# Projecting q and k chunks of two neighbouring batches in one pass, by way of a staging room and DRAM

### What does this kernel compute?

```python
# hidden_states (32, 256, 640), encoder_hidden_states (32, 256, 1024)
text, ip_h = encoder_hidden_states[:, :248], encoder_hidden_states[:, 248:]
q = split_heads(hidden_states @ w_q, 20)          # w_q (640, 640)
k, v = (split_heads(text @ w, 20) for w in (w_k, w_v))          # (1024, 640)
k_ip, v_ip = (split_heads(ip_h @ w, 20) for w in (w_k_ip, w_v_ip))
out = merge_heads(sdpa(q, k, v)) + merge_heads(sdpa(q, k_ip, v_ip, mask=ip_mask(bbox)))
return out @ w_out + b_out + hidden_states
```

### What does the change do?

For batches 1 to 29, two of the five q items and two of the five k items are computed for the batch and the one after it in one go: the moving operand takes both batches' columns (512 for q, 496 for k), in one bank of PSUM. Odd batches do so for chunks 3 and 4, even ones for chunks 1 and 2, so that each inner batch finds two chunks done by its predecessor. The half that belongs to the next batch is split into one room, `stash`, stored to DRAM (`qk_dram`), and loaded from there into `stacked` when its time comes. The lags of attention behind the projections grow by three steps or so; `stacked` is filled at a fixed step rather than when a k item ends; x and the context of the next batch are loaded and split earlier; v has three half rooms in turn; the share of projections in each step is dealt out by a rule (`dealt`) over a list of items, which has a v item between the two paired k items. VectorE splits items that end in the second half of a step during the next step. The masks lie in DRAM and are loaded for each batch.

```diff
-    WORK = [
-        ([("q", 0, 0, 5)], [("k", 0, 0, 8)]),
...
+    STACKS_LAG, SCORES_LAG, SHIFTS_LAG, PROBS_LAG, VALUES_LAG = 4, 7, 9, 10, 11
+    BURSTS = {0: (0,), 1: (), 2: (1, 2), 3: (), 4: (3, 4)}
...
+    def paired(b, kind, n):
+
+        return kind != "v" and 0 < b < B - 2 and n in ((3, 4) if b % 2 else (1, 2))
+
+    def own(b, c):
+
+        return b < 2 or c == 0 or b == B - 1 or c in ((3, 4) if b % 2 else (1, 2))
...
+    EVEN, ODD, FIRST = 1.08, 0.92, (0.85, 1.35)
+
+    def attention_columns(b, n):
+
+        if b == 0:
+            return HC * (S + 30) if n >= SCORES_LAG else 0
+        chunk = (n - VALUES_LAG) % UNITS
+        burst = BURSTS[chunk // 2] if chunk % 2 == 0 else ()
+        return HC * (S + 30) + (2 * HC * (S + 30) if n % 2 == PROBS_LAG % 2 else 0) + (
+            2 * HC * S * len(burst) + 700 * bool(burst))
+
+    def dealt(b, items):
+
+        def cost(kind, n):
+            width = {"q": S, "k": TEXT, "v": HALF}[kind]
+            return 3 * ((2 * width if paired(b, kind, n) else width) + 30)
+
+        total = sum(cost(*item) * BLOCKS[item[0]] for item in items)
+        mean = (total + sum(attention_columns(b, n) for n in range(STEPS))) / STEPS
+        edges = [0]
+        for n in range(STEPS):
+            share = (FIRST[n >= SCORES_LAG] if b == 0 else EVEN if n % 2 == PROBS_LAG % 2 else ODD)
+            room = mean * share - attention_columns(b, n)
+            edges += [edges[-1] + room / 2, edges[-1] + room]
+        halves, spent = [[] for _ in range(2 * STEPS)], 0
+        for kind, n in items:
+            for block in range(BLOCKS[kind]):
+                middle = spent + cost(kind, n) / 2
+                half = halves[max(at for at in range(2 * STEPS) if at == 0 or edges[at] <= middle)]
+                spent += cost(kind, n)
+                if half and half[-1][:2] == (kind, n):
+                    half[-1] = (kind, n, half[-1][2], block + 1)
+                else:
+                    half.append((kind, n, block, block + 1))
+        return [(halves[2 * n], halves[2 * n + 1]) for n in range(STEPS)]
...
+        m, n = (3, 4) if b % 2 else (1, 2)
+        return [("q", 0), ("k", 0), ("v", 0), ("q", m), ("v", 1), ("q", n), ("k", m), ("v", 2), ("k", n), ("v", 3)]
+
+    WORKS = [dealt(b, items_of(b)) for b in range(B)]
...
-    SCORES_LAG, SHIFTS_LAG, PROBS_LAG, VALUES_LAG = 4, 6, 7, 8
...
+        return [[("x", 1, b + 1)], [("x", 2, b + 1)], [("c", 0, b + 1), ("c", 1, b + 1)], [("c", 2, b + 1),
+                ("c", 3, b + 1)], [], [], [], [], [], after]
...
+    qk_dram = nc.dram_tensor("qk_dram", (4, CHUNKS, P, 4, S), F32, kind="Internal").ap()
...
+        V_HALVES = 3
+        v = sb("v", [P, V_HALVES, QB, HALF])
...
+        stash = sb("stash", [P, 2, S], F32R)
+        mask = sb("mask", [P, 2, QB, IP])
...
+                        if b < B - 2 and s == (8 if first(b) else 7):
+                            sp.wait_ge(acc_full, item_number(b, [item for item in order(b) if item[0] == "q"][-1]) + 1)
+                            load_x(b + 2)
...
+                            sp.wait_ge(acc_full, item_number(b, ("k", 4)) + 1)
                             load_residual(0)
-                        for kind, c in ends(b)[s][0] + ends(b)[s][1] if cur else []:
-                            if kind != "k":
-                                continue
-
-                            slot = stack_slot(turn, c)
-                            sp.wait_ge(kip_copied, chunk_number(b, c) + 1)
-                            if started(QB * (chunk_number(b, c) - STACKS + 1)):
-                                sp.wait_ge(scoresT_done, QB * (chunk_number(b, c) - STACKS + 1))
+                        got = chunk_at(b, turn, s, STACKS_LAG, prev, cur)
+                        ready = [got] if got and chunk_number(got[0], got[2]) >= STACKS else []
+                        if first(b):
+                            ready += [(b, turn, c) for kind, c in ends(b)[s][0] + ends(b)[s][1] if kind == "k" and c < STACKS]
+                        for cb, ct, c in ready:
+                            g, slot = chunk_number(cb, c), stack_slot(ct, c)
+                            if own(cb, c):
+                                sp.wait_ge(kip_copied, OWN_K[cb, c])
+                                parts = qk[:, QK_SLOT[cb, c], :, :].bitcast(F32)
+                            else:
+                                sp.wait_ge(stash_saved[(cb - 1) % 2], stash_period(cb - 1) + 16 * 4)
+                                parts = qk_dram[cb % 4, c]
+                            if g >= STACKS:
+                                sp.wait_ge(scoresT_done, QB * (g - STACKS + 1))
                             for t, (q_part, k_part) in enumerate(PAIRS):
                                 k_part += 2
                                 sp.dma_start(stacked[DH * t:DH * (t + 1), slot, :, :, :].bitcast(F32),
-                                             qk[:, slot, q_part:k_part + 1:k_part - q_part, :].bitcast(F32)
-                                             ).then_inc(stack_in[slot], 16)
+                                             parts[:, q_part:k_part + 1:k_part - q_part, :]).then_inc(stack_in[slot], 16)
+                        for kind, c in ends(b)[s][0] + ends(b)[s][1] if cur else []:
+                            if paired(b, kind, c):
+                                at = 0 if kind == "q" else 2
+                                sp.wait_ge(stash_ready, STASHED[b, kind, c] + 1)
+                                sp.dma_start(qk_dram[(b + 1) % 4, c, :, at:at + 2, :], stash[:, :, :].bitcast(F32)).then_inc(
+                                    stash_saved[b % 2], 16)
...
+            def hi_of(b, item, after):
 
                 kind, n = item
-                slot, at = stack_slot(turn, n), 0 if kind == "q" else 2
-                width = S if kind == "q" else TEXT
-                return [qk[:, slot, at + part, 0:width] for part in range(2)], width
+                width, at = (S, 0) if kind == "q" else (TEXT, 2)
+                if after:
+                    return [stash[:, part, 0:width] for part in range(2)]
+                return [qk[:, QK_SLOT[b, n], at + part, 0:width] for part in range(2)]
+
+            def columns_of(b, item, after):
+
+                kind, n = item
+                width, slot = (S, b % 2) if kind == "q" else (TEXT, (b + 1) % 2)
+                if not paired(b, kind, n):
+                    return acc[:, bank(b, item), 0:width]
+                slot = 1 - slot if after else slot
+                return acc[:, bank(b, item), slot * width:(slot + 1) * width]
...
+                    scale = SCALE if kind == "q" else 1.0
                     act.wait_ge(acc_full, item_number(b, item) + 1)
-                    if not first(b) or c >= QK_SLOTS:
-                        slot = stack_slot(turn, c)
-                        act.wait_ge(stack_in[slot], stack_count(b, turn, c) - 16 * len(PAIRS))
-                    nc.scalar.activation(hi, acc[:, bank(b, turn, item), 0:width], ACT.Copy,
-                                         scale=SCALE if kind == "q" else 1.0).then_inc(hi_done, 1)
+                    if paired(b, kind, c):
+                        number = STASHED[b, kind, c]
+                        if number % 4:
+                            act.wait_ge(stash_saved[b % 2], stash_period(b) + 16 * (number % 4))
+                        elif number:
+                            act.wait_ge(stash_saved[(b - 1) % 2], stash_period(b - 1) + 16 * 4)
+                        nc.scalar.activation(hi_of(b, item, True)[0], columns_of(b, item, True), ACT.Copy, scale=scale) \
+                            .then_inc(hi_done, 1)
+                    if kind == "q" and QK_BEFORE[b, c]:
+                        before = QK_BEFORE[b, c]
+                        act.wait_ge(stack_in[chunk_number(*before) % STACKS], 16 * len(PAIRS) * (
+                            chunk_number(*before) // STACKS + 1))
+                    nc.scalar.activation(hi_of(b, item, False)[0], columns_of(b, item, False), ACT.Copy, scale=scale) \
+                        .then_inc(hi_done, 1)
...
+                    def lo_of(after):
+                        (hi, lo), source = hi_of(b, item, after), columns_of(b, item, after)
+                        dve.wait_ge(hi_done, HI_NUMBER[b, kind, n])
+                        if kind == "q":
+                            return nc.vector.scalar_tensor_tensor(lo, source, SCALE, hi.bitcast(F32), ALU.mult, ALU.subtract)
+                        return nc.vector.tensor_tensor(lo, source, hi.bitcast(F32), ALU.subtract)
+
+                    def ip_columns(at, to):
+                        if at == 0:
+                            dve.wait_ge(k_ip_first, 2)
                         else:
-                            dve.wait_ge(pv_done, CHUNKS * b - (CHUNKS // 2 if half == 0 else 0))
-                        nc.vector.tensor_copy(v[0:rows, tb, half * HALF:(half + 1) * HALF], source[0:rows, 0:HALF]) \
```

(170 more changed lines are left out.)

100 lines of the change are left out of this document (58 added, 42 removed), and 9 rows, old and new, of the table WORK.

### Where does the old version spend its time?

One profiled execution on the slowest core, in us unless ns is written; L12 is line 12 of the kernel. 1 busy time (PEld: TensorE's weight loads), 2 busy tenths in 40 slices (PEclk: granted clock), 3 DMA queues, 4 the chain that ended last, 5 costly groups with the idle time before them and its releaser, 6 DMA issues.

```text
span 1973.6 us, 43645 instructions
## 1 busy us (share of the span) xinstructions
PE 1958.6 (99%) x15848; PEld 1811.0 (92%) x15848; DVE 1197.7 (61%) x3219; ACT 1207.7 (61%) x4029; POOL 573.5 (29%) x1415
## 2 busy tenths in 40 slices
PE   8999999999999999999999999999999999999999
PEld 8999999999999999999999999999999999888887
DVE  8666666666666666666666666666666666634332
ACT  7666666666666666666666666666676666521110
POOL 0333333333333333333333333333333333100000
PEclk9999999999999999999999999999999999999999
DMA  8867667776677766777777667776677768766664
GB/s 327 182 117 112 121 124 123 130 130 125 124 125 130 126 124 124 124 130 128 124 122 130 123 124 120 108 122 122 122 130 130 125 124 148 214 238 227 225 230 163
DMA packets 189942, 286.18 MB, mean 145 GB/s; under 512 B 22144, under 2 KB 146304, under 8 KB 185632
## 3 DMA queue, kind: packets, MB, share of 16 engines
q1 hardware_dynamic: 189296, 283.13, 70.7%
q10 hardware_dynamic: 432, 0.27, 0.0%
HBM read 113.60 MB, written 43.91 MB: 80 GB/s over the span
## 4 chain that ended last, share of the span: by engine, by line
PE 94%; DMA 2%; DVE 1%; ACT 1%; issue 1%; SPq 1%; ACTq 0%
PE acc L939 72%; PE scores L1046 8%; PE scoresT L1061 8%; PE pv L1029 7%; DMA stacked<-qk 1%; DMA ctx_in<-in_ctx_cols_dram 0%; DVE wv_lo L765 0%; DMA probsT<-in_L_xattn_w_v_ip_dram 0%; ACT scores L675 0%; DMA probsT<-in_key_rows_dram 0%; DVE neg_max L843 0%; SPq L465 0%; SPq L401 0%; ACT wk_hi L613 0%; ACT stacked L695 0%
## 5 line engine op out<-in xcount | busy, mean ns | idle before, releaser
L675 ACT ACTIVATE scores<-scores,neg_max 128x248 f32<-128x248 f32 x1280 | 564.8, 442 | 263.2 <-DVE neg_max L843 263.2
L724 ACT ACTIVATE probsT<-scoresT 128x1024 f32<-128x1024 f32 x320 | 333.0, 1041 | 184.6 <-PE scoresT L1061 184.5
L939 PE MATMUL acc<-wv_lo,cT_hi 128*128 128x320 f32 (+1 forms) x1264 | 389.8, 324 | 0.0
L843 DVE TENSOR_REDUCE neg_max<-scores 128x4 f32<-128x992 f32 x320 | 377.7, 1180 | 0.0
L574 POOL TENSOR_TENSOR shift<-neg_max,logs 128x8 f32<-128x8 f32 x320 | 64.9, 203 | 1046.2 <-ACT logs L688 953.3
L939 PE MATMUL acc<-cT_hi,wk_hi 128*128 128x248 f32 x1280 | 358.2, 280 | 0.0
L939 PE MATMUL acc<-cT_lo,wk_hi 128*128 128x248 f32 x1280 | 355.2, 278 | 0.0
L939 PE MATMUL acc<-cT_hi,wk_lo 128*128 128x248 f32 x1280 | 354.6, 277 | 0.0
L939 PE MATMUL acc<-wv_hi,cT_hi 128*128 128x320 f32 x1024 | 320.2, 313 | 0.4 <-DVE wv_lo L765 0.4
L939 PE MATMUL acc<-wv_hi,cT_lo 128*128 128x320 f32 x1024 | 315.8, 308 | 0.0
L675 ACT ACTIVATION_READ_ACCUMULATOR scores<-scores,neg_max 128x1 f32 x1280 | 265.0, 207 | 0.0
(11 more groups left out here) (129 smaller groups left out, 3684.0 us busy)
## 6 DMA issues: line engine op xcount, KB each, us to landing
stacked<-qk SPq DMA_DIRECT2D x480, 256.0 KB, 5.8
ctx_in<-in_ctx_cols_dram SPq DMA_DIRECT2D x32, 1024.0 KB, 8.5
x_in<-in_x_dram SPq DMA_DIRECT2D x32, 640.0 KB, 10.3
attn_dram<-attnT SPq DMA_DIRECT2D x160, 128.0 KB, 4.0
out_k<-in_x_dram SPq DMA_DIRECT2D x10, 1280.0 KB, 8.9
out_dram<-out_k SPq DMA_DIRECT2D x10, 1280.0 KB, 5.8
attn_raw<-attn_dram SPq DMA_DIRECT2D x16, 640.0 KB, 9.9
late<-attn_dram SPq DMA_DIRECT2D x16, 640.0 KB, 10.6
```

The costliest lines, as they stand in the source:

```text
L675: ins = nc.scalar.activation(scores[:, h, 0:TEXT], scores[:, h, 0:TEXT], ACT.Exp, bias=neg_max[:, r, 0, h:h + 1], accum_out=sums[:, r, 0, ...
L724: nc.scalar.activation(probsT[:, probs_slot(g), t, :, :], scoresT[:, :, :], ACT.Exp).then_inc(probsT_done, 1)
L843: nc.vector.tensor_reduce(neg_max[:, r, 0, :], scores[:, :, 0:TEXT], AX.X, ALU.max, negate=True).then_inc(max_done, 1)
L939: mm = nc.tensor.matmul(to, stationary(s_part, n), moving(m_part, n), start=(n == 0 and s_part == 0 and m_part == 0), stop=(n == blocks - ...
```

### How fast was the old version?

| | |
|---|---|
| time, median of 3 (lowest, highest) | 1976.52 us (1975.92, 1977.37) |
| the profiled execution: time, span | 1975.39 us, 1973.6 us |
| granted TensorE clock | 1.00 |
| TensorE matmul busy, weight load busy | 1958.6 us (99%), 1811.0 us (92%) |
| VectorE, ScalarE, GpSimd busy | 1197.7 (61%), 1207.7 (61%), 573.5 us (29%) |
| chain that ended last | TensorE 94%, DMA 2% |
| transfers of the main queue, share of 16 DMA engines | 283.13 MB, 70.7% |

### Faster or slower?

The edit cost 1.7% of the run time.

The kernel with the change takes 2010.79 us (median of 4, 2007.6 to 2010.91) against 1976.56 us: a ratio of 1.017, 95% interval 1.0155 to 1.0185. It is slower by 34 us, where 1957.5 us was forecast, 19 us less than before.

What follows compares the result with a forecast made beforehand. The prediction took TensorE to bound the main stretch, busy 1399.7 of 1400 us. From 1976.5 us it took off 26 us for fewer matmuls and added 7 us of waits: 1957.5 us, range 1945 to 1975.

Steps and rivals of the forecast that it cites:

- the wait of the late k: Scores in 14 even batches wait for the second paired k: 11.05 us against 10.15 us, taken as 0.5 us each, 7 us.
- the landing of the third transfer: On the second paired k's path in even batches: its third transfer lands 5.8 us after SyncE issues it.
- the two terms of VectorE: Before the second paired k's transfers: 2.75 us from the scores' start to the shift, then some 1.2 us of splits.
- The saving: On TensorE in 29 batches: 2262 fewer matmuls, each pair giving back 0.010 to 0.014 us, 23 to 32 us, taken as 26.
- VectorE, ScalarE and GpSimd do the same work and have room: On the three engines besides TensorE: work unchanged and room left, so nothing was added to the sum.
- The strongest way to the other side: Added stores slow the late transfer: TensorE held 2.4 us per even batch, odd ones lose something, near 1985 us; slower: chance 0.10.

### Why was the prediction wrong?

**Direction: wrong.** The forecast was 26 us saved on TensorE less 7 us of waits, 1957.5 us; the kernel took 2010.8 us and so became 34 us slower. Over the whole trace TensorE's issue cost fell by 12.7 us and its gaps grew by 47.8 us.

**Main cause: one late item, and what it held up.** In even batches the second of the two k chunks that are computed for two batches at once is finished so late that the transfers which lay it out for the scores land after the scores should start. With that chunk filled from another chunk's data, which were already in DRAM, the kernel took 1986.5 us instead of 2010.8: 24.3 us of the 34. The traces split that in two: 14 waits of 1.29 us for the transfer itself (18.1 us), and 6.5 us further on. SyncE, which issues in program order, was held at that transfer and issued the next batch's context load behind it; the load took 11.2 us to land, and 6.7 us where the late chunk was taken away. So GpSimd split late, the softmax's shift was late, and the transposed scores waited. With that k computed one item sooner and read from SBUF as before, both waits went in the same way, though others came (below).

**The step that failed first: the wait of the late k, taken as 0.5 us.** The prediction had found this deadline and worked it out as 11.05 us needed against 10.15 us to spare. Its own difference was 0.9 us, and it then took 0.5 us in each of 14 batches, 7 us. It was 1.29 us, and with what the late transfers did to the context load 1.76 us, 24.6 us in all. The path that the prediction traced was the right one: 11.25 us were needed and 10.02 us there (medians of the 14 batches). One term of it was too short, the landing of the third transfer, taken as 5.8 us, the median of all three parts, where the third takes 6.7 us; the two terms of VectorE were too long by 0.8 us together. A computed deficit should have gone into the sum whole, and what is transferred behind the late part with it.

**The saving was mis-sized by two.** It was 12.7 us and not 26. The prediction set two matmuls of 256 columns against one of 512 contiguous columns of the output projection and took 26 us for 2262 matmuls, 11.5 ns each, for q and k alike. Over the trace two q matmuls cost 238.5 ns and the paired one 230.3 ns (8.2 ns saved), two k matmuls of 248 columns 230.0 ns and the paired one 225.5 ns (4.5 ns saved). The prices that it read were nearly right: by the 226.9 ns that 512 contiguous columns cost, q would have saved 11.6 ns. But the paired operand is two blocks, one of each batch, and cost more than that for q and hardly less for k, which has 16 columns fewer. That the two blocks are the reason no run shows. The Trainium skill, page "TensorE: Matmul & The Clock Gate", section "Wait — 56ns, not 53.3ns?", gives a matmul its columns at 2.4 GHz and about 2.5 ns on top; by that an estimate of the saving would be 2262 x 2.5 ns = 5.7 us. Here the part on top was about 13 ns for contiguous columns (119.3 ns for 256, 226.9 ns for 512), and the measurement decides.

**"VectorE, ScalarE and GpSimd do the same work and have room", put at nothing in the sum: wrong for two of them.** Their totals hardly changed (GpSimd 573.5 to 576.4 us, VectorE 1197.7 to 1190.5 us). But the split of the context moved to the two steps in which VectorE turns a chunk's shifts for the transposed scores. VectorE's four short copies, 1.24 us before, took 2.48 us beside GpSimd's split. Of the 640 copies, the 575 that overlapped none of GpSimd's subtractions took at most 293 ns, the 65 that did up to 1353 ns; before the change none did. With the late k taken away a gap of 0.3 us remained at the transposed scores in each of 28 batches and 1.3 us in one more, 9.7 us. With the shift set ahead of the split on GpSimd the same gap remained, and the paired k waited for the context instead: 2023.9 us. The copies lose 1.24 us there, more than the 0.3 us by which the scores wait, so by estimate this remainder is due to the collision; no run took the collision away. The Trainium skill, page "GPSIMD Engine Reference", section "1. Specifications", says that GpSimd shares its SBUF interfaces with VectorE, with contention for some VectorE instructions; the trace's copies of 2.48 us against 1.24 us agree.

**The beginning and the end were left out of the sum.** Gaps grew by 4.2 us in the first 175 us and by 6.1 us after the last batch, where the softmax now runs three steps longer: by the view of waits, the scores there wait for ScalarE's exponentials (4.2 us) and a projection for VectorE's split (1.5 us). At the beginning two projections wait, 3.1 us for VectorE's split and 1.4 us for GpSimd's. No run separated these.

**The strongest way to the other side was the right place with the wrong reason.** It said that the added stores slow the late transfer. That transfer is late in being issued, not in landing: its three parts land 4.2, 5.6 and 6.7 us after their issue, to a tenth of a microsecond as before the change, and the DMA share fell from 0.72 to 0.65. And its wait of 2.4 us in each even batch came to no more than 1985 us because it was set against a saving twice too large.

**What holds of the whole:** without the late k the kernel is still 10.6 us slower than before (1986.5 against 1975.8 us, interval 0.4% to 0.7%). The saving of 12.7 us is outweighed by the 9.7 us at the transposed scores, some 10 us at both ends, and some 3 us of small gaps.

**One staging room and a v item between the two k's:** the half of a paired k that belongs to the next batch leaves through one room that the next one needs again, and the v item gives its store time. With the second k right behind the first, the k was early enough, ScalarE waited 69.3 us in all for the room, and the kernel took 2039.0 us. With one room, the order that gives the store its time is the one that makes the k late.

### What carries over to other kernels?

Where an engine is busy for 99.98% of a stretch, fusing work on it is worth only the fixed part of each instruction. Measure that part over thousands of instructions, and on the operand that the fused one will have: contiguous columns were cheaper here than two blocks of half as many. Look then at every deadline that the new order sets, put a computed deficit into the sum whole, and follow what SyncE issues behind the late transfer until it has landed. A total with much room says nothing of two engines whose work falls into the same microsecond.

### What was not expected of the hardware?

A moving operand of two blocks of 256 columns cost 230.3 ns, one contiguous operand of 512 columns 226.9 ns; two blocks of 248 columns cost 225.5 ns, hardly less than 512 contiguous ones. A VectorE copy of 32 x 256, 0.29 us by itself, ended only 0.15 us after the GpSimd subtraction that it overlapped (median of the 63 copies that took over 0.4 us, the longest 1.35 us). With the two paired k's computed one right behind the other, TensorE's waits were some 2.7 us long instead of 1.3 us, and its granted clock fell to the lower level right after some of them (0.97 over 200 us where it was 1.00), by estimate about 16 us at full speed on top of the waits themselves.
